# Convolution stage of a MetaFormer layer: the bias add goes from GpSimd to VectorE, the W_gat product behind the next convolution, and the taps are divided by column offset

## The diff under test

GpSimd only issues the loads of the residual. VectorE adds the output bias after the first three taps of the next group. The W_gat product of group g-1 is issued behind the convolution of group g+1 instead of before it, and the features made from it come after the normalisation. TensorE takes all taps with a column offset of -2 or +2 and the middle tap; VectorE the others. The numbers of taps on each engine, 11 and 14, stay as they were. The stores of the node features count on semaphores of their own. In the last stages three semaphores become one.

```diff
-    PE_TAPS = [17] + [q for q in range(14, TAPS) if q != 17]
-
-    DVE_TAPS = [2] + [q for q in range(14) if q != 2]
+    PE_TAPS = [12] + [q for q in range(TAPS) if q % 5 in (0, 4)]
+
+    DVE_TAPS = [2] + [q for q in range(TAPS) if q != 2 and q not in PE_TAPS]
...
             make_identity(pool, ident, ident_ok)
-            pool.wait_ge(const_in, 16 * NCONST)
...
-                    pool.dma_start(x_res[par][:, :, :], x_v[g]).then_inc(x_ready, 16)
-                    pool.wait_ge(x_ready, 16 * g + 16)
-                    pool.tensor_tensor(x_res[par][:, :, :], x_res[par][:, :, :],
-                                       bo_row[:, None, :].to_broadcast([P, TG, C]), ALU.add).then_inc(x_res_ok, 1)
+                    pool.dma_start(x_res[par][:, :, :], x_v[g]).then_inc(x_ready[par], 16)
...
                 last.then_inc(turn_done, 1)
+
+            def heads(g, par, first):
                 pe.wait_ge(tT_ok, 2 * g + 2)
+                if not first:
+
+                    pe.wait_ge(node_ok, g)
                 for t in range(TG):
                     for k in range(CC):
                         last = pe.matmul(h_ps[:, t, :], tT[par][:, k, t * P:(t + 1) * P], w_gat[:, k, :],
...
                 if not first:
                     turn(g - 1, 1 - par)
                 conv(g + 1, i + par, 1 - par)
+                if not first:
+                    heads(g - 1, 1 - par, isinstance(g, int) and g == 1)
...
                 begin_mix(i + par, 1 - par)
+                dve.wait_ge(x_ready[par], 16 * i + 16)
+                part_wait(dve, passed)
+                dve.tensor_tensor(x_res[par][:, :, :], x_res[par][:, :, :],
+                                  bo_row[:, None, :].to_broadcast([P, TG, C]), ALU.add).then_inc(x_res_ok, 1)
                 dve.wait_ge(o_done, g + 1)
                 dve.wait_ge(x_res_ok, g + 1)
...
                 dve.sem_inc(stats_ok, 1)
-                if not first:
-                    features(g - 1, 1 - par)
                 end_mix(g + 1, 1 - par)
...
                 last.then_inc(norm_ok, 1)
+                if not first:
+                    features(g - 1, i - 1 + par, 1 - par)
```

More of the change, by code:

```diff
@@ L842, in mix_and_normalise @@
         in_free = s.sem("in_free")
-        x_ready = s.sem("x_ready")
+        x_ready = [s.sem(f"x_ready{i}") for i in range(2)]
         x_free = s.sem("x_free")
@@ L857, in mix_and_normalise @@
         stored = [s.sem(f"stored{i}") for i in range(2)]
+        nodes_stored = [s.sem(f"nodes_stored{i}") for i in range(2)]
         dve_s = s.sem("dve_s")
@@ L931, in store_nodes @@
                 act.wait_ge(node_ok, g + 1)
-                act.dma_start(node_v[g], node[par][:, :, :]).then_inc(stored[par], 16)
+                act.dma_start(node_v[g], node[par][:, :, :]).then_inc(nodes_stored[par], 16)
             def one(g, i, par, first):
@@ L949, in _ @@
             for par in range(2):
-                act.wait_ge(stored[par], 48 * NG // 2)
+                act.wait_ge(stored[par], 32 * NG // 2)
+                act.wait_ge(nodes_stored[par], 16 + 16 * NG // 2)
         @block.tensor
@@ L999, in _, with close @@
             conv(0, 0, 0)
-            pairs(pe, one, lambda: turn(NG - 1, 1))
+            def close():
+                turn(NG - 1, 1)
+                heads(NG - 1, 1, False)
+            pairs(pe, one, close)
         @block.vector
@@ L1006, in _ @@
             dve.sem_inc(x_free, 2)
+            for k in range(2):
+                dve.sem_inc(nodes_stored[k], 16)
             dve.wait_ge(const_in, 16 * NCONST)
@@ L1044, in end_mix, with features @@
                 dve.sem_inc(in_free, 1)
-            def features(g, par):
+            def features(g, i, par):
+                dve.wait_ge(nodes_stored[par], 16 * i + 16)
                 dve.wait_ge(h_done, g + 1)
@@ L1069, in one @@
                 if not (isinstance(i, int) and i == 0):
-                    dve.wait_ge(stored[par], 48 * i)
+                    dve.wait_ge(stored[par], 32 * i)
                 dve.tensor_tensor(x2[par][:, :, :], o_ps[:, 0:TG, :], x_res[par][:, :, :], ALU.add).then_inc(x2_ok, 1)
@@ L1088, in close @@
                 step.start, step.n = MIX + NG * PER - FEATURES, 0
-                features(NG - 1, 1)
+                features(NG - 1, NG // 2 - 1, 1)
             pairs(dve, one, close)
@@ L1260, in combine @@
         limit_ok = s.sem("limit_ok")
-        limit_all = s.sem("limit_all")
         wide_ok = s.sem("wide_ok")
@@ L1265, in combine @@
         peak_ok = s.sem("peak_ok")
-        peak_all = s.sem("peak_all")
+        reduced = s.sem("reduced")
         table_ok = s.sem("table_ok")
@@ L1293, in combine @@
         kept_ok = s.sem("kept_ok")
-        most_ok = s.sem("most_ok")
         packed = s.sem("packed")
@@ L1428, in _ @@
             pool.wait_ge(peak_ok, 1)
-            pool.partition_all_reduce(peak[:, :], peak[:, :], P, REDUCE_MAX).then_inc(peak_all, 1)
+            pool.partition_all_reduce(peak[:, :], peak[:, :], P, REDUCE_MAX).then_inc(reduced, 1)
             pool.wait_ge(limit_ok, 1)
-            pool.partition_all_reduce(limits[:, 0:1], limits[:, 0:1], P, REDUCE_MAX).then_inc(limit_all, 1)
+            pool.partition_all_reduce(limits[:, 0:1], limits[:, 0:1], P, REDUCE_MAX).then_inc(reduced, 1)
             pool.wait_ge(kept_ok, 1)
-            pool.partition_all_reduce(most_kept[:, :], kept[:, 2:3], P, REDUCE_MAX).then_inc(most_ok, 1)
+            pool.partition_all_reduce(most_kept[:, :], kept[:, 2:3], P, REDUCE_MAX).then_inc(reduced, 1)
             pool.wait_ge(near_packed, 1)
@@ L1663, in _ @@
             dve.tensor_reduce(peak[:, :], src_logit.rearrange("p t h -> p h t"), AX.X, ALU.max).then_inc(peak_ok, 1)
-            dve.wait_ge(peak_all, 1)
+            dve.wait_ge(reduced, 1)
             high, own, tmp = dst_rows[:, :, GHD:], work[1][:, :, 0:GHD], work[0][:, :, 0:GHD]
@@ L1693, in _ @@
             take_output(0, 1)
-            dve.wait_ge(limit_all, 1)
+            dve.wait_ge(reduced, 2)
             step(dve.tensor_scalar(wide[:, :], limits[:, 0:1], RANGE, None, ALU.is_gt))
@@ L1864, in count_edges @@
             def count_edges():
-                dve.wait_ge(most_ok, 1)
+                dve.wait_ge(reduced, 3)
                 pack(dve.tensor_copy(counts[:, 0:1], most_kept[:, :]))
```

## What the kernel has to compute

```
lepe = depthwise_conv_5x5(v) + dw_b              # 25 taps per channel
out  = softmax(q_rot k_rot^T + mask) v_rot       # attention, stage before
x2   = x + (out + lepe) @ Wo + bo
t    = layernorm(x2)                             # per position, 256 channels
h    = t @ W_gat                                 # 16 columns
a_src = (h * att_src).sum(-1);  a_dst = (h * att_dst).sum(-1)   # per head
... graph softmax over the edges, top-2 gates, experts on t, x2 + gated sum
```

## The kernel as it stood

| what | before |
|---|---|
| median of 3 runs (lowest to highest) | 5602.45 us (5600.67 to 5603.82) |
| profiled execution, its own time / its span | 5594.26 us / 5592.7 us |
| one group: start of the Wo product to the next one (3640.22 to 3664.26 us) | 24.04 us |
| window 3663.20:3687.20 (24 us): busy PE / DVE / ACT / POOL | 21.97 / 22.00 / 1.17 / 2.78 us |
| the same window: granted TensorE clock, share of full speed | 0.93 |
| VectorE idle before `mix_yT`, put down to the convolution on TensorE, in the whole stage | 24.5 us in 22 groups |
| first and last residual add `mix_x` of the stage | 3360.8 and 3908.1 us |

### Its profile

One profiled execution on the slowest core, in us unless ns is written; L12 is line 12 of the kernel. 1 busy time (PEld: TensorE's weight loads), 2 busy tenths in 40 slices (PEclk: granted clock), 3 DMA queues, 4 the chain that ended last, 5 costly groups with the idle time before them and its releaser, 6 DMA issues. The chain is left out here.

```text
span 5592.7 us, 135243 instructions
## 1 busy us (share of the span) xinstructions
PE 4981.6 (89%) x44780; PEld 4149.8 (74%) x44780; DVE 4993.2 (89%) x10202; ACT 3325.5 (59%) x6416; POOL 1237.6 (22%) x1347
## 2 busy tenths in 40 slices
PE   6857999999999999999999989999789997899980
PEld 4536888888888888888888876666668886666670
DVE  7867999999999999999999989999499883899858
ACT  4537999999999999999999960000112222111110
POOL 0001020020110211102111111110000297688700
PEclk9988999999999999999999999999899999999995
DMA  4442223123222222222222112222411212111129
GB/s 135 137 132 79 67 77 95 64 74 94 77 72 83 78 76 89 76 68 94 69 81 83 61 53 92 94 94 82 132 38 47 80 49 74 22 23 22 25 86 351
DMA packets 337649, 464.79 MB, mean 83 GB/s; under 512 B 137680, under 2 KB 262224, under 8 KB 318304
## 3 DMA queue, kind: packets, MB, share of 16 engines
q1 hardware_dynamic: 275520, 384.95, 20.9%
q0 software_dynamic: 26176, 40.45, 3.6%
q10 hardware_dynamic: 35808, 37.59, 1.9%
HBM read 339.26 MB, written 123.63 MB: 83 GB/s over the span
## 5 line engine op out<-in xcount | busy, mean ns | idle before, releaser
L677 PE MATMUL att_turn<-att_ident,att_prob 128*128 128x128 f32 x10368 | 1782.4, 281 | 87.8 <-DVE att_pair L769 87.7
L753 DVE CUSTOM_DVE_ANT_0 att_prob<-att_score,att_mask 128x768 f32<-128x768 f32 x1728 | 1634.7, 946 | 80.7 <-PE att_score L664 35.4
L709 ACT ACTIVATE att_prob<-att_prob,att_neg_max 128x768 f32<-128x768 f32 x1728 | 1631.6, 945 | 80.4 <-DVE att_neg_max L762 58.2
L720 ACT ACTIVATE att_pair<-att_turn 128x384 f16<-128x384 f32 (+1 forms) x3456 | 1519.7, 496 | 28.5 <-PE att_turn L677 27.3
L769 DVE SCALAR_TENSOR_TENSOR att_pair<-att_turn,att_pair 128x384 f16<-128x384 f32 x2688 | 1400.9, 551 | 16.8 <-ACT att_pair L720 8.3
L677 PEld LDWEIGHTS att_turn<-att_ident,att_prob 128*128 128x128 f32 x10368 | 1159.1, 141 | 344.9 <-DVE att_pair L769 133.4
L646 PE MATMUL att_out_ps<-att_v,att_pair 128*128 128x65 f16 x16128 | 894.1, 193 | 21.5 <-POOL att_v L607 21.5
L664 PE MATMUL att_score<-att_k,att_q 128*128 128x512 f16 (+1 forms) x3456 | 850.9, 328 | 49.9 <-DMA att_k<-scr_k_parts 41.9
L646 PEld LDWEIGHTS att_out_ps<-att_v,att_pair 128*128 128x128 f16 x16128 | 825.3, 97 | 50.2 <-POOL att_v L607 21.8
L1484 ACT ACTIVATE gat_hidden<-gat_h_ps,gat_b 128x256 f32<-128x256 f32 x576 | 241.1, 470 | 983.7 <-PE gat_h_ps L1541 983.7
L640 PE MATMUL att_out_ps<-att_v_whole,att_pair 128*128 128x33 f32 x4608 | 580.2, 264 | 0.0
(11 more groups left out here) (234 smaller groups left out, 4462.0 us busy)
## 6 DMA issues: line engine op xcount, KB each, us to landing
att_mask<-in_mask SPq DMA_DIRECT2D x144, 1152.0 KB, 5.1
scr_y<-gat_y SPq DMA_DIRECT2D x144, 256.0 KB
gat_list_space<-scr_y SPq DMA_DIRECT2D x36, 1024.0 KB, 11.7
att_q<-scr_q_parts SPq DMA_DIRECT2D x384, 48.0 KB
att_k<-scr_k_parts SPq DMA_DIRECT2D x64, 288.0 KB
mix_win<-scr_v_pad SPq DMA_DIRECT2D x25, 576.0 KB, 4.2
mix_att<-scr_att_rows SPq DMA_DIRECT2D x25, 384.0 KB, 3.2
qkv_x_in<-in_x POOLq DMA_DIRECT2D x24, 384.0 KB, 5.8
```

The source lines that it names most:

```text
L677: last = pe.transpose(turn_ps[tj % T_RING][:, t * P:(t + 1) * P], prob[tb][:, t, tj * P:(tj + 1) * P], ident[:, :])
L709: act.activation(span, span, ACT.Exp, bias=neg_max[b % 2][:, t:t + 1], scale=-1.0)\
L720: act.activation(part[:, :], turn_ps[tj % T_RING][:, :GT], ACT.Identity, scale=P_SCALE)\
L753: dve.tensor_tensor_reduce(out=prob[b][:, t, part * KC:(part + 1) * KC], in0=score_ps[k % 2][:, :KC], in1=mask[t][:, part * KC:(part + 1) ...
```

## Expected

TensorE narrowly bounds the 24.04 us groups, then VectorE: less 0.86 (to 1.1) wait, plus 1.1 bias add, less 0.65 disturbance and 0.1 to 0.2 for features gives about 23.4 us; some 23 periods save about 14 us: 5588 us, range 5577 to 5600.

## Timing with the edit

New time over old: 0.9972, so close to no change.

The kernel takes 5586.65 us after the change (median of 8 runs, 5583.12 to 5591.09) and 5602.8 us before it (8 runs beside them, 5600.67 to 5605.16). The ratio is 0.9972, with a 95% interval of 0.9963 to 0.9981: a gain of 16 us. The stage that was changed is 18.25 us shorter in the traces.

A forecast was written before the change was run, and what follows sets the result against it.

The forecast's parts named there:

- disturbance by GpSimd's add: VectorE's 22 late taps: without GpSimd's 2.15 us add beside them, 12.4 us instead of 13.05, so 0.65 us come back.
- TensorE sets the period before, and the W_gat product lies on its way: TensorE narrowly bounds each 24.04 us group; moving the product takes 0.96 + 1.51 us off its way to the convolution's end.
- VectorE then sets the period: With TensorE done over 2 us earlier, VectorE bounds each group and its 0.86 us wait for the convolution goes.
- The convolution "as slow as now": TensorE's convolution keeps its slow first half, 8.85 us against 7.07 for the second; TensorE still finishes over 2 us earlier.
- The forecast's way to a slower kernel: TensorE runs the convolution's whole first half and the Wo product slowly: period near 26 us, about 5645 us; slower 0.07.
- The bias add on VectorE: VectorE gains an add in each group: 0.96 us plus a gap of some 0.15 us, counted as 1.1 us.
- The end of waiting: VectorE per group: 0.86 to 1.1 us of convolution wait goes, and 0.1 to 0.2 us as features stop waiting.
- The division of taps "hardly matters": The new split of taps between TensorE and VectorE: 368 to 384 columns each, the same count, so hardly any effect.

## Afterwards

### Why the prediction was right, and where its terms were off

The main cause of the gain is the W_gat product's new place. With that product and the features made from it put back ahead of the convolution and the late taps, the stage takes 611.3 us, as long as before the change (610.8 us), and the kernel 5607.4 us; with it behind the convolution the stage takes 592.5 us. The forecast of 5588 us, with VectorE taking over from TensorE as the engine that sets the period, came out in its direction and its size (5586.65 us). That it came within 1.4 us is partly luck. The forecast saved 0.64 us in each of 23 periods, 14 us in all; the periods gave 19.2 us, mainly since the disturbance by GpSimd's add was under-sized, and the end of the stage 3.0 us, while its start, which the forecast did not have, took 3.9 us back. Of the 18.25 us that the traces then show for the stage, the times show 16.

**TensorE sets the period before, and the W_gat product lies on its way: right.** Before, VectorE waited for the convolution in 22 groups, 24.5 us in all; after, in one group. In the last two groups before the change, where no GpSimd add ran, the late taps took only 11.50 us, and the period was still 24.04 us: relief for VectorE alone gave nothing. TensorE's way from the start of the Wo product to the end of the convolution was 22.9 us (3640.22 to 3663.15 us) and is 20.2 us (3657.16 to 3677.36 us), or 18.5 us in groups with a fast Wo product.

**VectorE then sets the period: right, and this is where most of the freed time stays.** TensorE gains 2.7 us or more per group and the period falls by 0.84 us in the mean (23.80 to 22.96). TensorE's waits for yT ahead of the Wo product grow from 29.4 to 51.5 us. The old division of taps shows the dependence directly: with 0.09 us less work on VectorE per group the period falls by 0.10 us.

**The convolution "as slow as now": wrong, without effect on the sum.** The forecast kept a first half of 8.85 us. It takes 6.99 us after the change, and 8.77 us in most groups when the W_gat product is put back ahead of it. The slow half is the second thing that held TensorE back, and the forecast, which had seen both, took off only the first, the wait and the product. Three groups of the kernel before show it apart; this is one of them:

```profile
3573.54 1.51 PE L979 MATMUL mix_h_ps<-mix_w_gat,mix_tT 128*128 128x16 f32 x12 [0.96 <-ACT mix_tT L926]
...
3574.90 7.16 PE L962 MATMUL mix_conv<-mix_win,mix_diag 128*128 128x384 f32 x22
...
3591.05 1.02 DVE L1042 TENSOR_TENSOR mix_yT<-mix_conv,mix_acc 128x384 f32<-128x384 f32 x2
```

The wait and the product are where they were, but the first half takes 7.16 us, VectorE does not wait, and the period is 23.06 us (23.30 and 23.07 in the other two) instead of 24.04. With the W_gat product put back in the changed kernel there are three such groups too, at 22.85 to 23.02 us. So without the slow half the old place would have cost nothing, since VectorE's own round is about that long. That taking out the wait and the product would have been enough with the slow half kept is an estimate: 23.88 us, the period with the product put back, less 0.96 and 1.51 is 21.4 us, below VectorE's round of 23.0 us. The slow stretch moved rather than vanished: the Wo product, 2.86 us before, takes 4.4 to 5.5 us in about every other group. That costs nothing here, since VectorE needs the Wo product only when its early taps and the bias add are done. The forecast's way to a slower kernel, a slow half convolution and a slow Wo product together, did not come.

**The disturbance by GpSimd's add: right in kind, under-sized.** This is the term that was off. The forecast took 0.65 us per group from the spacing of eight undisturbed taps; it measured 1.46 us (late taps 13.06 to 11.60 us). The error was in dividing the busy time of one shape's taps (4.5 us for 8) as if that were their spacing. The last two groups before the change, with no GpSimd add and their 22 taps at 11.50 us, held the right term; this is one of them:

```profile
3887.95 11.50 DVE L1021 SCALAR_TENSOR_TENSOR mix_acc<-mix_win,mix_taps,mix_acc 128x376 f32<-128x376 f32 x22
```

Half of the missing 0.8 us was taken up elsewhere, as the sum below shows.

**The bias add on VectorE: 1.1 us forecast, 1.05 us measured** (from its start to that of the residual add). Against it stands the disturbance: with the bias add back on GpSimd, which then again waits for the constants before it loads the residual, the stage takes 594.3 us, and against the changed kernel with that wait (589.2 us) the move is worth 5.2 us.

**The end of waiting: right in size for the convolution, not for the features.** The forecast credited 0.86 to 1.1 us for the wait on the convolution and 0.1 to 0.2 us for the features, which no longer wait for their product. The wait before yT was 0.86 and 1.11 us in turn and is 0.12 us. (The mean of 1.1 us over 22 groups holds 2.4 and 2.7 us of the last two.) The features gave nothing: from their start to the next instruction it took 0.82 us before the change; after it, it takes 0.83 us in one group and 1.19 us in the next, where VectorE's loop, which does two groups per turn, comes round. For such a pair of groups in mid-stage the sum is 48.08 us before, less 1.73 for the waits and 2.91 for the taps, plus 2.11 for the bias add, 0.37 for the features and 0.14 between the early taps and the add that follows them: 46.06 us. 46.05 us is measured, 22.81 and 23.24 us, so 23.0 us each, where the forecast was 23.4.

**Not foreseen: the start.** GpSimd issues its first two residual loads without waiting for the constants. The last constant then lands 7.6 instead of 4.3 us after its issue, and the first diagonal matrix is built 11.0 instead of 7.65 us after the first constant's load. With that wait put back alone the last constant takes 4.2 us and the stage is 3.4 us shorter.

**The division of taps "hardly matters": right.** With the old division put back the stage is 2.25 us shorter.

These values of single parts undone do not add up to the gain, and need not: as long as TensorE sets the period, relief for VectorE is worth nothing.

### What to carry to other kernels

When two engines take turns in a loop and one waits only 0.9 us per round for the other, taking 2.7 us off the waited-for engine is worth little more than that 0.9 us plus what the second engine can be relieved of; so relieve both at once, and size the second engine's round from rows where the disturbance is absent (here the last two groups). A small product that waited for another engine's copy was better issued behind the long work that does not need it, here also because the long work then no longer ran in the slow stretch. Loads that are not needed first should not be issued ahead of the constants that start a stage: here that cost 3.4 us.

### What the runs showed of the hardware

When GpSimd's add of 128x768 fp32 values fell beside VectorE's scaled adds on SBUF, one of the two stood still. Before the change, one tap of a group took 2144 ns against a median of 598 ns; with the bias add put back on GpSimd it was 2157 against 602 ns. In 4 of the 22 groups in which that run's add fell beside late taps, the add took 9.2 to 9.3 us instead of 1.8 to 2.3 us, and the taps were not slowed; the kernel before had two such adds at the start of the stage, of 10.1 us each. The Trainium skill says of this pair of engines, on the page "SBUF — State Buffer", section "SBUF: two separate sides", that they share a pair of ports which is "an exclusive lock, not a bandwidth split". By that rule the loser stands still for a whole instruction. The first kind of group agrees: one tap lost 1.55 us beside an add of 1.8 to 2.3 us. In the second kind the add lost some 7 us, the rest of a whole chain of taps, which the rule as quoted does not tell; why the chain wins in some groups is not shown.

TensorE's granted clock fell behind light work in most groups. Windows of the kernel before (busy us, instructions, granted clock, share of transfers, GB/s): the W_gat product, the start of the convolution, the rest of it.

```profile
3644.70:3646.10 1.40, 1.40 (x13) 1.00 0.32 117
3646.10:3650.50 4.40, 4.40 (x10) 0.61 0.72 220
3650.50:3663.20 12.70, 12.65 (x49) 1.00 0.04 8
```

Windows of the kernel after: an idle stretch, the Wo product behind it, then another group's Wo product.

```profile
3653.70:3657.16 3.46, 0.00 (x0) 1.00 0.00 0
3657.16:3661.60 4.44, 4.44 (x13) 0.62 0.64 226
...
3679.98:3682.67 2.69, 2.69 (x12) 1.00 0.48 146
3703.22:3708.70 5.48, 5.48 (x13) 0.50 0.58 184
```

A share of 0.50 is the lower level, 1.2 of 2.4 GHz; 0.61 mixes the two. Before the change the fall came behind 0.96 us of waiting and 12 products of 16 columns, and it hit the convolution; after it, it comes behind an idle stretch and hits the Wo product, which has slack. Light work did not always bring a fall. In 3 groups of the kernel before, the same wait and product stood ahead of a first half of 7.16 us at a granted clock of 1.00; after the change, the Wo product at 3679.98 us ran at 1.00 although 1.41 us of the W_gat product and 1.37 us of idle time stood before it. What decides between the two is not shown. What the runs do show is that moving light work moved the slow stretch from a place that counts to one that does not.
